# Reordered gates and mixing, and an opening with its weight products moved forward, in a fused attention and feed-forward kernel

## The diff under test

It changes the order on all five engines. In the opening, 20 blank products on zeros become 11; the constants are loaded later; the update matrices arrive as two loads with a semaphore each; two `update_product`s come ahead of the first mixing and the other two move forward by one place; the merging and splitting of `wfull` moves ahead of the rotary work on VectorE; three of four low parts of `w2b2` go to GpSimd (two before), all four of `wo` to VectorE (two before). `fused_product(0)` and `(1)` move from `body(0)` to the end of the opening, `(4)` to `body(1)`. Waits for all four chunks become waits for one.

In every body, the gate's copy of the two chosen indices to float moves to ScalarE, the reciprocals of the row sums come after the small gate operations, and the mixing for the next pair comes ahead of the transposes.

```diff
-CHOOSE_STEPS, GATE_STEPS = 6, 9
+CHOOSE_STEPS, GATE_STEPS = 3, 8
-BLANK_PRODUCTS = 20
+BLANK_PRODUCTS = 11
 # SyncE
-            sp.dma_start(const[:, :], consts).then_inc(sm["const_in"], 16)
...
             load_tokens(0, 0)
+            sp.dma_start(const[:, :], consts).then_inc(sm["const_in"], 16)
 # GpSimd
+            w2b2_low(0)
+            w2b2_low(1)
             k_blocks_low(0, 0)
-            for c in range(C // 2, C):
-                pool.wait_ge(sm["w2b2_h"], c + 1)
-                subtract(w2b2_lo[:, c, :], w2b2_raw[:, c, :], w2b2_hi[:, c, :], sm["w2b2_l"])
+            w2b2_low(2)
 # ScalarE
-            for dst, src in ((afbf_sb[:, :, :], afbf), (cw[:, 0:2, :], cs)):
-                act.dma_start(dst, src).then_inc(sm["update_in"], 16)
+            act.dma_start(cw[:, 0:2, :], cs).then_inc(sm["cw_in"], 16)
+            for e in range(2):
+                act.dma_start(afbf_sb[:, e::2, :], afbf[:, e::2, :]).then_inc(update_in[e], 16)
...
             def gate_exp(p, t):
+                act.wait_ge(sm["gate_steps"], GATE_STEPS * (2 * p + t) + CHOOSE_STEPS)
+                nc.scalar.copy(idxf[:, :], idx8[:, 0:2]).then_inc(sm["gate_exp"], 1)
...
+                if pair(n + 1):
+                    mix_high(n + 1, 0)
                 k_high(n, 1)
                 q_high(n, 1)
-                if pair(n + 1):
-                    mix_high(n + 1, 0)
...
             value_copy(0, 0)
+            full_high(0)
+            full_high(1)
+            w2b2_high(0)
+            full_high(2)
             mix_high(0, 1)
-            w2b2_high(0)
             w2b2_high(1)
+            w2b2_high(2)
+            w2b2_high(3)
             k_high(0, 0)
             q_high(0, 0)
+            full_high(3)
             k_blocks_high(0, 0)
             value_copy(0, 1)
-            w2b2_high(2)
-            w2b2_high(3)
             mix_high(1, 0)
-            full_high(0)
-            full_high(1)
-            full_high(2)
             k_high(0, 1)
             q_high(0, 1)
-            full_high(3)
+            fused_high(0)
...
             exps(q, 2)
             x1_high(p, 0)
             probs_T_copy(q, 1)
+            x1_high(p, 1)
             exps(q, 3)
-            x1_high(p, 1)
 # VectorE
-                step(nc.vector.max_index(idx8[:, :], top8[:, :], logits[:, :]))
-                step(nc.vector.tensor_copy(idxf[:, :], idx8[:, 0:2]))
+                count(nc.vector.max_index(idx8[:, :], top8[:, :], logits[:, :]))
...
                 row_sums(k, 3)
                 if pair(p):
                     weigh_experts(p, 0)
+                row_inverses(k, 3)
+                if pair(p):
+                    gate_hidden(p, 0)
...
             mix_low(0, 0)
+            full_weight(0)
+            full_weight(1)
+            full_weight(2)
+            full_low(0)
             rope_cosines(0, 0)
             rope_sines(0, 0)
             mix_low(0, 1)
             rope_add(0, 0)
-            full_weight(0)
+            full_low(1)
+            full_weight(3)
             k_low(0, 0)
             q_low(0, 0)
-            full_weight(1)
-            full_weight(2)
-            w2b2_low(0)
-            w2b2_low(1)
+            full_low(2)
+            w2b2_low(3)
+            full_low(3)
...
             k_low(0, 1)
             q_low(0, 1)
-            full_weight(3)
+            fused_weight(0)
             row_sums(0, 0)
-            full_low(0)
-            full_low(1)
-            full_low(2)
-            full_low(3)
+            row_inverses(0, 0)
 # TensorE
                 scores(k, 1)
+                if k == 1:
+                    fused_product(4)
...
-                if k == 0:
-                    fused_product(0)
                 scores(k, 2)
                 if k == 0:
-                    fused_product(1)
+                    fused_product(2)
...
                 scores(k, 3)
                 if k == 0:
-                    fused_product(2)
+                    fused_product(3)
...
-                if k == 0:
-                    fused_product(4)
-                    transpose_qk(n, 1)
-                elif k < PAIRS - 2:
+                if 0 < k < PAIRS - 2:
                     project_kv(n, 1)
                     output_layers(p, 1, 0)
                     output_layers(p, 1, 1)
-                    transpose_qk(n, 1)
-                else:
-                    transpose_qk(n, 1)
-                    output_layers(p, 1, 0)
                 if pair(n + 1):
                     mix(n + 1, 0)
+                if k == PAIRS - 2:
+                    output_layers(p, 1, 0)
+                transpose_qk(n, 1)
...
-            pe.wait_ge(sm["const_in"], 16)
             update_product(0)
+            update_product(1)
             mix(0, 0)
-            update_product(1)
+            update_product(2)
             project_kv(0, 0)
             project_q(0, 0, 0)
             project_q(0, 0, 1)
             mix(0, 1)
-            update_product(2)
+            update_product(3)
             project_kv(0, 1)
             transpose_qk(0, 0)
             project_q(0, 1, 0)
             project_q(0, 1, 1)
             mix(1, 0)
-            update_product(3)
+            fused_product(0)
             scores(0, 0)
             transpose_qk(0, 1)
+            fused_product(1)
```

More of the change, by code:

```diff
@@ L167, in gated_columns @@
             return output_banks(p, t)[0][:, HALF:HALF + P]
-        names = """const_in cond_in update_in wf_in w2_in wo_in a2r_in bias_in zeroed wqkv_h wqkv_l wo_h wo_l
-            scaled wprod wfull_sb wfull_h wfull_l w2b2_h w2b2_l fused_sb fused_h fused_l a2r_h a2r_l
+        names = """const_in cond_in cw_in wf_in w2_in wo_in a2r_in bias_in zeroed wqkv_h wqkv_l wo_h wo_l
+            scaled wprod wfull_sb wfull_h wfull_l w2b2_h w2b2_l w2b2_l_pool fused_sb fused_h fused_l a2r_h a2r_l
             mixed hT_h hT_l q_done kv_done rope_terms roped v_out qT kT qT_h qT_l kT_h kT_l kbd_h kbd_l
@@ L173, in program @@
             wo_done x1_sum x1_h x1_l fin gate_steps gate_exp gated ghT ghT_h ghT_l fin2 y_sb
-            xres_in ids_in biased wo_l_pool x1_l_last"""
+            xres_in ids_in biased x1_l_last"""
         sm = {n: sem(n) for n in names.split()}
@@ L177, in program @@
         x_in = [sem(f"x_in{t}") for t in range(2)]
+        update_in = [sem(f"update_in{e}") for e in range(2)]
         w_in = [sem(f"w_in{t}") for t in range(2)]
@@ L267, in _ @@
             v_to_dram(0, 1)
-            sp.wait_ge(sm["w2b2_l"], C)
+            sp.wait_ge(sm["w2b2_l"], 1)
+            sp.wait_ge(sm["w2b2_l_pool"], C - 1)
             sp.dma_start(wo_raw, wo).then_inc(sm["wo_in"], 16)
@@ L326, in fused_low, with w2b2_low @@
                     subtract(bc_lo[:, :], fused[:, m % 2, :], bc_hi[:, :], sm["fused_l"])
-            def wo_low(c):
-                pool.wait_ge(sm["wo_h"], C)
-                subtract(wo_lo[:, c, :], wo_raw[:, c, :], wo_hi[:, c, :], sm["wo_l_pool"])
+            def w2b2_low(c):
+                pool.wait_ge(sm["w2b2_h"], c + 1)
+                subtract(w2b2_lo[:, c, :], w2b2_raw[:, c, :], w2b2_hi[:, c, :], sm["w2b2_l_pool"])
             def body(k):
@@ L348, in body @@
                     fused_low(0)
-                    wo_low(0)
                 normalise(k, 2)
@@ L357, in body @@
                 k_blocks_low(n, 0)
-                normalise(k, 3)
-                if k == 0:
-                    fused_low(2)
-                    wo_low(1)
+                if k > 0:
+                    normalise(k, 3)
                 if k in (0, PAIRS - 2):
                     rope_sum(n, 1)
+                    if k == 0:
+                        normalise(k, 3)
                     shift(n, 0)
@@ L369, in body @@
                 if k == 0:
+                    fused_low(2)
                     fused_low(3)
+            w2b2_low(0)
+            w2b2_low(1)
             k_blocks_low(0, 0)
-            for c in range(C // 2, C):
-                pool.wait_ge(sm["w2b2_h"], c + 1)
-                subtract(w2b2_lo[:, c, :], w2b2_raw[:, c, :], w2b2_hi[:, c, :], sm["w2b2_l"])
+            w2b2_low(2)
             shift(0, 0)
@@ L489, in body @@
                     probs_T_copy(p, 3)
+                k_blocks_high(k, 1)
+                exps(k, 1)
                 if k == 1:
                     fused_high(C)
-                k_blocks_high(k, 1)
-                exps(k, 1)
                 value_copy(n, 0)
@@ L506, in body @@
                     x1_high(p, 0)
+                if k == 0:
+                    fused_high(1)
                 k_high(n, 0)
@@ L511, in body @@
                     x1_high(p, 1)
-                if k == 0:
-                    fused_high(0)
-                    fused_high(1)
                 k_blocks_high(n, 0)
@@ L662, in row_sums, with row_inverses @@
                 nc.vector.tensor_reduce(rowsum[:, u % 2, :], att[:, u % 2], AX.X, ALU.add).then_inc(sm["summed"], 1)
+            def row_inverses(k, u):
                 dve.wait_ge(sm["summed"], unit(k, u) + 1)
```

(96 more changed lines are left out.)

1 line of the change is left out of this document (removed).

## The program it belongs to

```python
h = einsum('bct,bcd->bdt', x, cond_weights[condition])        # mixing of the 32 tokens of a sequence
q, k, v = h @ Wq.T, h @ Wk.T, h @ Wv.T                        # 32 query heads, 8 key heads, 16 wide
attn = softmax(rope(q) @ rope(k).T / 4 + causal)              # per sequence, 32 x 32
x = x + (attn @ v) @ Wo.T                                     # x1
logits = x1 @ Wr.T + 5 * one_hot(language)                    # 8 experts, the best two
gates = softmax over the top 2, zero elsewhere
c = x1 @ W.T + 2 * sum_e gates_e * (x1 @ A_e.T) @ B_e.T
out = x1 + c @ Wf.T + bias + sum_e w_e * (c @ Af_e.T) @ Bf_e.T
```

## Baseline

| | before |
|---|---|
| median of 3 runs | 323.68 us (323.51 to 323.69) |
| the profiled execution | 323.1 us, its span 321.3 us |
| mean granted TensorE clock | 0.992 |
| PE (TensorE) busy | 304.2 us, 95% of the span |
| DVE (VectorE) busy | 224.2 us, 70% |
| POOL (GpSimd) busy | 154.1 us, 48% |
| ACT (ScalarE) busy | 139.5 us, 43% |

### Its profile

How to read it: one execution, slowest core, us unless ns; L and a number is a source line. 1 busy time by engine, 2 the same in 40 slices (tenths; PEclk the granted TensorE clock), 3 DMA queues, 4 the chain that set the end, 5 groups by cost and what they waited for, 6 DMA issues and landing times.

```text
span 321.3 us, 6149 instructions
## 1 busy us (share of the span) xinstructions
PE 304.2 (95%) x2164; PEld 271.1 (84%) x2164; DVE 224.2 (70%) x516; ACT 139.5 (43%) x343; POOL 154.1 (48%) x139
## 2 busy tenths in 40 slices
PE   7897999989999999999999999999999999899995
PEld 7575788768988898979897998889897988797995
DVE  1559877976579666867678757966676858865553
ACT  1547457154724543353626362454435361633210
POOL 1015558967634565345634663456635473553010
PEclk9999799999999999999999999999999999999999
DMA  7942320031004120413023210412040200403001
GB/s 279 411 162 36 146 53 3 11 108 29 25 9 141 44 44 0 114 39 85 1 51 99 50 38 6 143 43 46 0 117 0 51 1 10 114 0 100 35 33 66
DMA packets 33712, 22.03 MB, mean 69 GB/s; under 512 B 21650, under 2 KB 27922, under 8 KB 33298
## 3 DMA queue, kind: packets, MB, share of 16 engines
q1 hardware_dynamic: 32242, 16.12, 18.1%
q10 hardware_dynamic: 1440, 5.52, 4.4%
HBM read 16.39 MB, written 5.24 MB: 67 GB/s over the span
## 4 chain that ended last, share of the span: by engine, by line
PE 52%; DVE 33%; ACT 4%; POOL 4%; issue 3%; DMA 1%; SPq 1%; DVEq 0%
PE b_out L944 17%; PE b_qkv L944 15%; PE b_s L944 5%; DVE rowsum L662 4%; DVE gates L727 3%; DVE rope_cos L623 2%; DVE rope_sin L630 2%; PE b_mix L954 2%; PE b_po L1030 2%; DVE rowmax L658 2%; POOL wqkv_raw L295 2%; PE b_out L1101 2%; DVE idxf L715 2%; PE b_po L1014 2%; ACT Kbd_hi L441 2%
## 5 line engine op out<-in xcount | busy, mean ns | idle before, releaser
L295 POOL TENSOR_TENSOR wqkv_raw<-wqkv_raw,rowmax 128x512 f32<-128x512 f32 x32 | 33.7, 1053 | 54.4 <-DVE rowmax L658 54.4
L944 PE MATMUL b_out<-fw_hi,wfull_hi 128*128 128x324 f32 x208 | 50.0, 313 | 0.7 <-DVE wfull_hi L604 0.7
L300 POOL TENSOR_TENSOR wqkv_raw<-wqkv_raw,rowinv 128x512 f32<-128x512 f32 x32 | 34.7, 1083 | 32.6 <-DVE rowinv L664 32.6
L944 PE MATMUL b_qkv<-wqkv_hi,hT_hi 128*128 128x256 f32 (+1 forms) x120 | 42.2, 352 | 3.7 <-DVE hT_lo L604 3.1
L312 POOL TENSOR_TENSOR Kbd_lo<-kT_lo,const 128x512 fp32r<-128x512 f32 x32 | 33.1, 1055 | 21.7 <-DVE kT_lo L604 21.7
L455 ACT ACTIVATE wqkv_raw<-wqkv_raw 128x512 f32<-128x512 f32 x32 | 20.2, 631 | 51.8 <-POOL wqkv_raw L295 51.8
L944 PE MATMUL b_qkv<-wqkv_lo,hT_hi 128*128 128x256 f32 (+1 forms) x120 | 41.2, 343 | 0.0
L944 PE MATMUL b_qkv<-wqkv_hi,hT_lo 128*128 128x256 f32 (+1 forms) x120 | 41.1, 342 | 0.0
L441 ACT ACTIVATE Kbd_hi<-kT_hi,const 128x128 fp32r<-128x128 f32 x128 | 39.2, 394 | 0.0
L944 PEld LDWEIGHTS b_out<-fw_hi,wfull_hi 128*128 128x128 f32 x208 | 35.7, 188 | 1.7 <-DVE wfull_hi L604 1.0
L944 PE MATMUL b_out<-fw_lo,wfull_hi 128*128 128x324 f32 x104 | 32.2, 310 | 0.0
(11 more groups left out here) (194 smaller groups left out, 777.0 us busy)
## 6 DMA issues: line engine op xcount, KB each, us to landing
xt<-x_dram SPq DMA_DIRECT2D x16, 256.0 KB, 3.0
wfull<-xT_dram SPq DMA_DIRECT2D x8, 512.0 KB, 3.5
out_dram<-afbf_sb SPq DMA_DIRECT2D x16, 256.0 KB, 2.1
wqkv_raw<-wqkv_dram ACTq DMA_DIRECT2D x4, 384.0 KB, 6.7
w2b_raw<-w2b_dram ACTq DMA_DIRECT2D x1, 1280.0 KB, 8.2
afbf_sb<-afbf_dram ACTq DMA_DIRECT2D x1, 1024.0 KB, 5.0
wbd<-wcond_dram SPq DMA_DIRECT2D x64, 4.0 KB, 1.7
wfull<-wf_dram ACTq DMA_DIRECT2D x1, 1024.0 KB, 5.2
```

The source lines that it names most:

```text
L295: nc.gpsimd.tensor_tensor(att[:, u % 2], att[:, u % 2], m, ALU.subtract).then_inc(sm["shifted"], 1)
L300: nc.gpsimd.tensor_tensor(att[:, u % 2], att[:, u % 2], r, ALU.mult).then_inc(sm["normed"], 1)
L944: last = nc.tensor.matmul(dst, a, b, start=(first and c == 0 and n == 0), stop=(final and c == len(chunks) - 1 and n == 2))
```

## A guess before measuring

The prediction took TensorE, busy 95% of the span, to bound the kernel. Its terms, 3.7 (opening) + 1.0 (steady bodies) + 0.5 (end) = 5.2 us, gave 318.5 us, with a range of 315.9 to 321.3 us.

## On the chip

New time over old: 0.9759, so faster.

| | before | after |
|---|---|---|
| median | 323.60 us (323.19 to 323.69, 4 runs) | 315.79 us (314.92 to 316.33, 4 runs) |
| ratio | | 0.9759, 95% interval 0.9731 to 0.9786 |
| the profiled execution, its span | 323.1 us, 321.3 us | 315.35 us, 313.5 us |
| PE busy | 304.2 us, 95% | 298.5 us, 95% |
| DVE busy | 224.2 us, 70% | 210.1 us, 67% |

The account below looks back on a forecast made before the run.

Parts of the forecast that it names:

- 3.7 from the opening: Opening: filled waits, faster products and an update product moved ahead make 5.1 us, of which 3.7 us were counted.
- 1.0 from the steady bodies: Steady bodies: mixing moved forward should take away about 1.0 of the 1.7 us TensorE waits for its low parts.
- 0.5 from the end: Near the end: the earlier copy should take away about 0.5 of 0.69 us of TensorE waiting.
- the index copy's move to ScalarE: Each gate: it relieves VectorE, not the bound there, and adds a handover; counted as nothing.
- the waits of 1.5 us for the rotary sum and 0.6 us for a low part: Opening: TensorE waits behind VectorE's weight merging and splitting; two fused products moved there should fill these 2.1 us.
- 1.4 us off for fewer products and the attention's chain together: First body: fewer products cover the attention's chain over three engines, so 3.7 of the opening's 5.1 us were counted.
- The clock: Opening: some seven large products ran slowly at a granted clock of about 0.8; holding it up saves 1.4 us.
- The way to the other side: Opening: low clock before first mixing, late weight loads; no gain there, about 325 us; slower by over 0.2%: chance 0.06.

## Afterwards

### Why the prediction was wrong

It forecast faster, which held, at 318.5 us; 315.8 us were measured. It had 5.2 us: 3.7 from the opening, 1.0 from the steady bodies, 0.5 from the end. By the starts of the transposition of k in the two traces it was 1.25 us lost up to the third pair of tiles, 6.8 us gained in the five bodies behind it, and 2.2 us gained from there to the end. Two steps failed, in opposite directions: what VectorE's short operations in the bodies are worth, priced far too low, and the new opening, priced as a gain where it was a loss.

**The main cause of the gain is VectorE's queue in the steady bodies.** A body went from 35.07 to 33.70 us. With the gate changes alone it took 34.07 us and the kernel 317.4 us instead of 323.2 us; with the gates, the mixing order and the last orderings, but the old opening, 33.70 us and 314.2 us. The forecast said that VectorE (busy 70%) "is not the bound there" and priced the index copy's move to ScalarE at nothing; the new place of the reciprocals and the dropped waits had no term at all. The price of the copy was nearly right, if it is taken alone (0.10 us a body); what failed is the reason, and that the rest of the gate changes was left out. TensorE's next products wait for VectorE's last small results. Around each gate VectorE stood behind GpSimd twice: the copy of two indices took 0.5 to 0.7 us in the bodies and ended just after a GpSimd operation, where at its shortest, at the end of the kernel, it took 0.17 us, and the operation that forms the gates, on 8 elements a partition, took 1.01 us instead of 0.21 us. It had been placed just behind the reciprocal of the row sums, and that reciprocal releases GpSimd's normalising of 1.05 us; both ended together. With the reciprocals alone put back in front, in the otherwise changed kernel, it took 0.79 us again, and a body 34.05 us.

The Trainium skill, page "SBUF — State Buffer", section "SBUF: two separate sides", states that the port pair which VectorE and GpSimd share is "an **exclusive lock**, not a bandwidth split", and that a VectorE operation with two inputs in SBUF takes part in it when GpSimd's reads SBUF. By that rule the trace agrees: the gates' operation has two inputs there, and ended 0.02 us after GpSimd's, while the low part of q, which reads one input from PSUM, took 0.67 or 0.68 us with GpSimd busy or not.

The two steps don't add. In the changed kernel, undoing the reciprocals' place cost 0.35 us a body and undoing the index copy 0.10 us; undoing both and the dropped waits between the small operations (which is the kernel with the mixing order alone) cost 1.43 us. From the start of the index search to the end of the gated values VectorE took 1.85 us in the changed kernel, 2.64 us with the first undone, 2.39 us with the second, and 3.57 us in the kernel before. An estimate from these: TensorE has about 0.44 us of slack there; what is beyond that counts in full (0.79, 0.54 and 1.72 us late, less 0.44, are 0.35, 0.10 and 1.28 us). The slack is taken from the first two, so only the third tests it, and there it falls 0.15 us short of the 1.43 us measured. What the dropped waits alone give was not run.

**The mixing ahead of the transposes, priced at 1.0 us in all.** The wait for its low part did go, as forecast. Alone, though, the reordering made the kernel 0.2% slower (a body of 35.13 us): the gated values and the low part of q came late in its place, by 0.51 and 0.42 us. It pays only with the shorter queue, 0.37 us a body there (34.07 to 33.70 us). Reading one wait from the table and taking it off was the failed step; the next one was right behind it. The sizes were too small as well: a body showed 0.73 us of idle TensorE, and 1.37 us were gained. The ends of products are modelled, so waits are recorded too short: in one place the starts leave 0.62 us between two products, of which 0.34 us is called a wait.

**The opening, priced at a gain of 3.7 us, cost about 1.2 us.** With everything but the new opening the kernel took 314.2 us, 0.4% less than with it. The forecast filled the waits of 1.5 us for the rotary sum and 0.6 us for a low part with fused products, and put both down to VectorE's queue of weight work. The filling happened: there are 0.5 us of waiting for the rotary sum left. The cause was only half named: in the kernel before, that sum itself took 2.04 us beside two GpSimd subtractions (rows of VectorE and GpSimd, before), where it takes 0.81 to 0.83 us with GpSimd idle.

```profile
28.31 2.04 DVE L638 TENSOR_TENSOR qk<-rope_cos,rope_sin 128x640 f32<-128x640 f32 x1
```

```profile
26.56 3.10 POOL L290 TENSOR_TENSOR w2b_lo<-w2b_raw,w2b_hi 128x640 fp32r<-128x640 f32 x2 [1.51 <-ACT w2b_hi L417]
```

Three things ate the gain:

- The loads. With the update matrices as two loads in pieces of 2 KB, all that stood behind them came later: 309 GB/s instead of 390 GB/s between 5 and 10 us, and the first projection started at 15.97 us instead of 13.58 us. With one load again the kernel took 313.1 us, 2.3 us less by the ratios. This was in the diff, and the forecast counted it as nothing. With it mended, the new opening is worth 1.1 us (ratios 0.9688 and 0.9721), still not 3.7.
- The subtractions given to GpSimd. One of them took 2.25 us and another 2.13 us, where two took 3.10 us before, and two of VectorE's subtractions of the merged weights, with both inputs in SBUF, took 2.05 and 2.03 us beside them, where the four took 0.82 us each on the mean before. The next lines are of VectorE and GpSimd in the changed kernel:

```profile
23.43 2.05 DVE L609 TENSOR_TENSOR wfull_lo<-wfull,wfull_hi 128x512 fp32r<-128x512 f32 x1
...
26.21 0.67 DVE L609 TENSOR_TENSOR QT_lo<-b_qkv,QT_hi 128x512 fp32r<-128x512 f32 x1
...
29.45 2.03 DVE L609 TENSOR_TENSOR wfull_lo<-wfull,wfull_hi 128x512 fp32r<-128x512 f32 x1
```

```profile
22.68 2.25 POOL L292 TENSOR_TENSOR w2b_lo<-w2b_raw,w2b_hi 128x640 fp32r<-128x640 f32 x1 [0.24 <-ACT w2b_hi L420]
...
28.81 2.13 POOL L292 TENSOR_TENSOR w2b_lo<-w2b_raw,w2b_hi 128x640 fp32r<-128x640 f32 x1
```

- A new wait. In the first body TensorE has three fused products fewer, but the attention's chain and VectorE's weight work (`wo`, the router, the biases) are still there: near 69 us it waits 2.55 us for the low part of q. In the kernel before it was 1.42 us there, for the low part of the mixing; with the new bodies and the old opening, 1.57 us, so that about 1.0 us of it comes with the new opening. The forecast took 1.4 us off for fewer products and the attention's chain together, too little for all three. What each of these last two costs in the end was not run.

**The clock, priced at 1.4 us.** The forecast read a granted clock of about 0.8 for the slow products at 34 us. That is the mean of the slice; the products at 0.63 us stand in a stretch of 3.4 us at 0.50, which is the lower level of 1.2 GHz. Such a stretch is there in the changed kernel too, at 70 us behind the new wait. At 34 us the term was not real. Nine executions of the kernel before in one session had a mean granted clock between 0.989 and 1.000 and all took 323.15 to 323.43 us. And with the gate changes alone the profiled execution had no such stretch, yet the next pair's transposition started at 46.53 us instead of 46.56 us, behind a wait of 0.74 us for GpSimd's rotary sum: there the chain over the other engines sets the time, not TensorE. At 70 us it is not free. The two kernels with the new bodies and the old opening run the same work there: from the product behind the wait near 69 us to the next pair's transposition it is 14.27 us with the slow stretch and 13.45 us without. The changed kernel's four executions fit that (315.35 and 314.92 us at 0.993 and 0.994, 316.22 and 316.33 us at 0.989 and 0.988), but four are too few to show it.

**The end, priced at 0.5 us of the 0.69 us wait.** The wait went, but the cause was only half named: with the earlier copy on ScalarE alone it stayed at 0.69 us, and it went when the low part on VectorE was put ahead of the row sums too, which gave 1.0 us. The whole stretch from the last pair's transposition gave 2.2 us, and the gate changes have a share in that: with the gate changes alone it was 62.7 us instead of 63.5 us.

The way to the other side, a low clock before the first mixing and late loads in the opening, was half right: the loads were late, but the granted clock was 1.00 from 5 to 15 us. And it was priced as if nothing else could pay.

### What to carry to other kernels

Where VectorE and GpSimd both read SBUF, put VectorE's short two-input operations ahead of the instruction that releases a long one on GpSimd, and look for short operations with long durations: 128x8 in 1.01 us is a wait. A busy share of 70% says nothing on whether an engine's last results come in time; follow what a wait's releaser itself stood behind, and ask who is next in line before taking the wait off. Cutting a load in two to start earlier can make everything behind it later; here the pieces also got shorter, from 8 KB to 2 KB.

### What the runs showed of the hardware

- A VectorE operation whose own work takes 0.21 us was recorded with 1.01 and 0.79 us, when it started 0.06 and 0.27 us into GpSimd's operation of 1.05 us; its record covers the waiting.
- Subtractions of VectorE on 128x512 elements with one input in PSUM kept their 0.67 to 0.69 us beside a busy GpSimd; those with both inputs in SBUF went from 0.82 to 2.05 us.
- With 1 MB as two strided loads in 2 KB pieces, against one load with 8 KB a partition, the core's DMA moved 309 and 390 GB/s over the same 5 us, at a DMA share of 1.00 in both. The Trainium skill, page "DMA: Bandwidth & Descriptors", section "Specifications", gives 512 B as the least transfer for the line's rate. The measurement does not agree for this pair of loads, and it decides, but it does not tell the length of the pieces from the number of loads.
- A stretch of 3.4 us at the lower granted clock of TensorE cost nothing at 34 us, where GpSimd's rotary sum sets the next transposition (46.56 us with it, 46.53 us without), and 0.8 us at 70 us (14.27 us with it, 13.45 us without, to the next transposition).
